# More unread matmuls around the first group of layer 1, and an earlier split of the dense input, in a three-layer interaction network

## The diff under test

Three things: `keep_busy` between the prologue and layer 1 of chunk 0 issues four matmuls, not two; one more is issued within the first group of chunk 0's layer 1, between the matmuls on z_hi and the wait for z_lo; and VectorE runs `split_dense` (two subtractions on 16 rows, whose results the tower reads) ahead of layer 1 of chunk 0, not ahead of the layer 0 that follows it. In its new place VectorE's `wait_ge(dense_high, 2)` stands ahead of the first product of chunk 0.

```diff
--- before.py
+++ after.py
@@ -69,7 +69,8 @@
 GATHERS_AT = {14: GATHERS}
 RING = 7
 
-WARM_BEFORE, WARM_BETWEEN = 4, 2
+
+WARM_BEFORE, WARM_BETWEEN, WARM_LOW = 4, 4, 1
 SPLIT_RING = 5
 
 LAG = 2
@@ -566,8 +567,6 @@
                             low(i, owed.pop(0), run)
                     if g == END0 + 1 and not first:
                         pool2(i - 1)
-                    if first and g == N1:
-                        split_dense()
                     product(c, g, run)
                     owed.append(g)
                     if len(owed) > LAG:
@@ -589,6 +588,7 @@
             for g in LAYER0:
                 product(Chunk(0), g, PROLOGUE)
             split_low(2)
+            split_dense()
             iteration(Chunk(0), first=True)
             with dve.Fori(1, CHUNKS - 1, 2) as i:
                 iteration(Chunk(i, 1))
@@ -756,7 +756,7 @@
 
         @block.tensor
         def _(pe):
-            def group(c, g, run=None):
+            def group(c, g, run=None, meanwhile=lambda: None):
                 layer, j, n, m = group_of(g, run)
                 i = c.n
                 acc = accs[(c.parity + (layer == 0 and run != PROLOGUE)) % 2]
@@ -780,6 +780,7 @@
                     half = [t for t in tiles if layer and t == LAST_TILE]
                     multiply([(w[0:k, split_tiles[layer, t], :], z_hi[0:k, r, t - j, :])
                               for t in tiles for w in ((w_lo,) if t in half else (w_lo, w_hi))], first, False)
+                    meanwhile()
                     lo_ready = {"V": z_lo_by_vector, "G": z_lo_by_gpsimd}[m]
                     pe.wait_ge(lo_ready, split_made(i, g, m, run))
                     final = multiply([(w_hi[0:k, split_tiles[layer, t], :], z_lo[0:k, r, t - j, :]) for t in tiles],
@@ -849,7 +850,10 @@
                     if g == END0 + 1:
                         pe.wait_ge(h2_ready, i * 2 + 2)
                         pe.wait_ge(direct1_ready, i + 1)
-                    group(c, g, run)
+                    if first and g == 0:
+                        group(c, g, run, meanwhile=lambda: keep_busy(WARM_LOW))
+                    else:
+                        group(c, g, run)
 
             def keep_busy(times):
```

## The computation

```python
e = jnp.stack([tbl_f[ids[:, f]] for f in range(39)], axis=1)   # 512 samples x 39 fields x 16
h = x = e
for i in range(3):                                            # W_i: (39, Fk, 128), Fk = 39, 64, 64
    out = relu(jnp.einsum('bfd,bgd,fgs->bsd', x, h, W[i]) + b[i][None, :, None])
    if i != 2: h, direct = out[:, :64], out[:, 64:]
    else:      direct = out
    outs.append(direct)
z = jnp.sum(jnp.concatenate(outs, axis=1), axis=-1)           # 512 x 256
h = jnp.concatenate([z, dense_ctx], axis=1)                   # 512 x 272
h = relu(h @ W_top1 + b_top1); h = relu(h @ W_top2 + b_top2); y = h @ W_top3
```

## The kernel as it stood

| | |
|---|---|
| median of 3 runs | 622.12 us (621.84 to 623.67) |
| the profiled execution's own time; its span | 625.67 us; 623.9 us |
| busy share of PE, DVE, ACT, POOL | 95%, 91%, 55%, 79% |
| chain that ended last | PE 93%, DMA 4%, POOL 1%, issue 1%, DVE 1% |
| GpSimd's subtraction for z_lo (POOL L443), mean of 144 | 2402 ns |
| idle time of PE: before L857; before the matmuls of L767 | 25.5 us; 0.7 (DVE), 2.2 (ACT z_hi), 1.2 (POOL z_lo) us |
| mean granted TensorE clock | 0.995 of full speed |

### One profiled run, no edit

One profiled execution on the slowest core, in us unless ns is written; L12 is line 12 of the kernel. 1 busy time (PEld: TensorE's weight loads), 2 busy tenths in 40 slices (PEclk: granted clock), 3 DMA queues, 4 the chain that ended last, 5 costly groups with the idle time before them and its releaser, 6 DMA issues.

```text
span 623.9 us, 7866 instructions
## 1 busy us (share of the span) xinstructions
PE 592.2 (95%) x2018; PEld 380.4 (61%) x2018; DVE 569.7 (91%) x540; ACT 341.2 (55%) x398; POOL 494.5 (79%) x310
## 2 busy tenths in 40 slices
PE   0379999999999999999999999999999999999998
PEld 0137575766667575766667575766657575766763
DVE  2279999999999999999999999999999999999771
ACT  1344664737465664737465664737455663737443
POOL 6638798989889898989889898989889898919460
PEclk9998999999999999999999999999999999999999
DMA  7485765536364654636364654635364654623000
GB/s 234 118 259 184 225 220 165 182 106 195 117 216 161 210 167 160 188 90 199 124 226 151 209 168 137 179 127 193 126 226 152 208 165 165 205 72 144 1 0 0
DMA packets 77767, 99.38 MB, mean 159 GB/s; under 512 B 28751, under 2 KB 32079, under 8 KB 77626
## 3 DMA queue, kind: packets, MB, share of 16 engines
q1 hardware_dynamic: 69676, 92.96, 45.8%
q10 hardware_dynamic: 2958, 4.99, 2.4%
q0 software_dynamic: 5120, 1.29, 1.9%
HBM read 97.93 MB, written 5.47 MB: 166 GB/s over the span
## 4 chain that ended last, share of the span: by engine, by line
PE 93%; DMA 4%; POOL 1%; issue 1%; DVE 1%; ACTq 0%; ACT 0%; SPq 0%; POOLq 0%; DVEq 0%
PE acc L767 90%; DMA x_tiles<-x_scratch 1%; PE z_psum L821 1%; DMA gathered_x<-table_dram,rows 1%; DMA x_scratch<-gathered_x 1%; POOL gathered_x L434 0%; DVE z L508 0%; DMA x_scratch<-x_scratch 0%; POOL z_lo L443 0%; ACTq L730 0%; PE z_psum L792 0%; PE z_psum L797 0%; ACT h L635 0%; ACT z_hi L623 0%; PE h L792 0%
## 5 line engine op out<-in xcount | busy, mean ns | idle before, releaser
L443 POOL TENSOR_TENSOR z_lo<-z,z_hi 128x1024 fp32r<-128x1024 f32 x144 | 341.4, 2402 | 58.2 <-ACT z_hi L623 55.4
L508 DVE TENSOR_TENSOR z<-x_tiles,h 128x1024 f32<-128x1024 f32 (+2 forms) x288 | 325.1, 1182 | 23.7 <-DMA x_tiles<-x_scratch 13.9
L767 PE MATMUL acc<-z,w_raw 128*128 128x512 f32 (+1 forms) x544 | 243.7, 596 | 0.7 <-DVE z L508 0.7
L623 ACT ACTIVATE z_hi<-z 128x1024 fp32r<-128x1024 f32 x144 | 152.6, 1059 | 142.4 <-DVE z L508 135.6
L767 PE MATMUL acc<-z_hi,w_lo 128*128 128x512 f32 x480 | 210.0, 437 | 2.2 <-ACT z_hi L623 2.2
L434 POOL DMA_INDIRECT gathered_x<-table_dram,rows x160 | 152.1, 951 | 50.5 <-issue 48.7
L767 PE MATMUL acc<-z_hi,w_hi 128*128 128x512 f32 x448 | 176.8, 395 | 0.0
L767 PEld LDWEIGHTS acc<-z,w_raw 128*128 128x128 f32 (+1 forms) x544 | 103.4, 191 | 114.3 <-issue 103.0
L767 PE MATMUL acc<-z_lo,w_hi 128*128 128x512 f32 x480 | 151.9, 398 | 1.2 <-POOL z_lo L443 1.2
L508 DVE TENSOR_TENSOR z_psum<-x_tiles,h 128x1024 f32<-128x1024 f32 x96 | 117.2, 1221 | 0.5
L518 DVE TENSOR_TENSOR z_lo<-z_psum,z_hi 128x1024 fp32r<-128x1024 f32 x96 | 115.0, 1216 | 0.3 <-ACT z_hi L623 0.2
(11 more groups left out here) (54 smaller groups left out, 78.6 us busy)
## 6 DMA issues: line engine op xcount, KB each, us to landing
x_tiles<-x_scratch SPq DMA_DIRECT2D x80, 512.0 KB, 5.4
x_tiles<-x_scratch SPq DMA_DIRECT2D x32, 1024.0 KB, 5.4
x_tiles<-x_scratch SPq DMA_DIRECT2D x16, 256.0 KB, 7.2
x_tiles<-x_scratch SPq DMA_DIRECT2D x32, 128.0 KB, 6.2
x_same_in<-x_scratch SPq DMA_DIRECT2D x47, 78.0 KB
x_scratch<-x_scratch SPq DMA_DIRECT2D x15, 234.0 KB
gathered_x<-table_dram,rows POOLq DMA_INDIRECT x160, 2.4
x_tiles<-w_split_dram ACTq DMA_DIRECT2D x1, 1152.0 KB, 5.6
```

What stands on the lines that cost most here:

```text
L443: nc.gpsimd.tensor_tensor(z_lo[0:k, q, 0:n, :], z[0:k, s, 0:n, :], z_hi[0:k, q, 0:n, :].bitcast(F32), ALU.subtract)\
L508: nc.vector.tensor_tensor(to, in0, h.unsqueeze(1).broadcast_to([k, n, COLS]), ALU.mult).then_inc(z_ready, 1)
L623: nc.scalar.activation(z_hi[0:k, q, 0:n, :], of, ACT.Copy)\
L767: final = nc.tensor.matmul(acc[:, :], w, of, start=(begins and u == 0), stop=(ends and u == len(pairs) - 1))
```

## A guess before measuring

TensorE was taken to set the end, waiting for nothing from 45.65 until the tower. Dip -3.05, split +0.13 and GpSimd +0.4 sum to -2.5 us, giving 619.6 us, range 618.8 to 621.9.

## Measured

Run time stayed within half a per cent, down by 0.24%.

| | before | changed |
|---|---|---|
| median of 15 runs | 623.67 us (621.84 to 625.02) | 621.62 us (620.36 to 623.91) |
| ratio, 95% interval | | 0.9976 (0.9964 to 0.9987) |
| span of the profiled execution | 623.9 us | 618.8 us |
| mean granted clock of that execution | 0.995 | 1.000 |
| TensorE's waits in the main part (L767), ACT z_hi / POOL z_lo / DVE z | 2.2 / 1.2 / 0.7 us | 0.5 / 0.5 / 0.8 us |

The account below looks back on a forecast made before the run.

Parts of the forecast that it names:

- What bounds the kernel there: Chunk 0's start: waits chain from the product at 40.82 to the matmul at 45.65; then TensorE waits for nothing until the tower.
- The waits and the unread matmuls: Between prologue and layer 1, and behind the high part: idle shrinks to 0.3 and 0.4 us, clock stays at 2.4 GHz.
- GpSimd would hold the fourth group and cost 0.4 us: Chunk 0's layer 1: GpSimd's back-to-back subtractions, 2.40 us each from 43.2, delay the fourth group's low part, costing 0.4 us.
- The sum for a launch: Whole change: -3.05 + 0.13 + 0.4 = -2.5 us, reaching the end at 619.6 us.
- the term of 3.05 us for the dip: TensorE's clock dip: 3.4 us lost, about 0.35 us of it ahead of 45.65 while idle; at most 3.05 us on the chain.
- The move of the split: VectorE's wait for h: two pieces of about 0.75 us replace 1.37 us, +0.13 us; time returns ahead of layer 0, unawaited.
- The strongest way to the other side: Short idle stretches still lower the clock, perhaps later; nothing gained, 0.13 us added: 622.3 us; no separate chance given.

## Looking back

### Why the prediction was right about the cause and wrong about the size

The main cause is shown: the time that the change saves is time that TensorE spent at half clock in layer 1 of chunk 0, 6.8 us of it in the traced launch, and the unread matmuls remove it. With them the clock was 1.0 in all 32 launches of the two kernels that had both sets (more between the prologue and layer 1, one within the first group); without them it fell in 62 of 64 launches. What follows layer 1 of chunk 0 kept its length (562.10 and 561.95 us). The earlier split is needed beside them: it takes away a wait that TensorE meets only once its clock stays up.

Point by point:

- **What bounds the kernel there.** It was said that TensorE, from the low part of the first group on, waits for nothing, so that lost clock goes straight to the end. Right: across eight traced launches of six kernels the rest of the span, from the layer 0 behind chunk 0's layer 1 on, was 561.95 to 562.35 us, whatever had happened before it.
- **The waits and the unread matmuls.** They were to leave 0.3 and 0.4 us of idle time and delay no real work. The trace has 0.49 and 0.34 us (0.84 and 0.35 in another launch), and the clock stays up. Right.
- **GpSimd would hold the fourth group and cost 0.4 us.** Right: the group waits for GpSimd's z_lo, and from its start to the next group's it takes 1.60 us, where it took 1.17 us before, so that the wait costs 0.43 us.
- **The sum for a launch.** It was 3.05 us for the dip at most, less 0.4 and 0.13 us: 2.5 us. The two profiled launches show a stretch between the prologue's relu and layer 0 of 22.41 us before and of 19.94 us after, 2.47 us less; with the 0.43 us for GpSimd, and none for the split, that makes 2.9 us for the dip. Another launch of each kernel gave 22.34 and 20.30 us, 2.04 us less.
- **The step that failed: the term of 3.05 us for the dip was read from one launch and taken for every launch.** The trace of the kernel before happened to be of a launch with a long dip (6.8 us at half clock, mean clock 0.995). Of 64 launches of that kernel only half were of this kind (32 at 0.994 or 0.995); 30 had a mean clock of 0.997, and 2 had none. The one trace at 0.997, of the changed kernel without the matmul in the first group, has a dip of 3.4 us and a stretch of 21.29 us. Against the mean of 19.94 and 20.30 us, a long dip costs 2.3 us and a short one 1.2 us; weighted by the 64 launches that gives an estimate of 1.7 us for the gain, where 2.5 us had been forecast. The two comparisons gave ratios of 0.9976 (0.9964 to 0.9987) and 0.9967 (0.9954 to 0.9980), which is 1.5 and 2.1 us. The forecast's would have been 619.6 / 622.12 = 0.9960, outside the first interval and inside the second.
- **What the spans add, and what they don't.** Mean spans of the kernel before were 621.55 us at 0.994 or 0.995, 620.80 us at 0.997 and 619.85 us at 1.0 (two launches), against 619.65 us for 20 launches of the changed kernel. The order is as it should be, but these are not all launches of one comparison: in the 47 of the first group of runs the two kinds of dip lie 1.0 us apart (621.71 and 620.68 us), in the 17 of the second not at all (621.14 and 621.14 us), and the changed kernel's own mean was 619.86 us in one comparison and 619.02 us in the other, always at full clock. Starts that differ by up to 3.2 us blur so small an effect.
- **Where the forecast time started from.** Of the 2.0 us between the forecast of 619.6 and the measured 621.62 us, 1.55 us are the level of the kernel before: its first three runs had a median of 622.12 us, all 15 one of 623.67 us.
- **Even a long dip doesn't always cost as much.** With only the split moved, the dip was as long (6.8 us) but began within the wait for z_hi; 0.9 us of it passed in a wait for GpSimd that TensorE had anyway, and the stretch was 21.59 us.
- **The move of the split.** It was said to cost 0.13 us on the chain and to give back time where nobody waits. Both parts missed. The cost differs by launch: the time from the relu to the first z_hi matmul was 3.88 us before (43.27 - 39.39), 3.88 us in one launch of the changed kernel (40.79 - 36.91) and 4.23 us in another. And VectorE is awaited ahead of layer 0 as soon as the clock stays up: with the unread matmuls alone, TensorE waited 0.58 us there for a product behind the split, the stretch took 20.69 us, and the ratio was 0.9993 (0.9981 to 1.0005). Moved alone, the split gave 0.9999 (0.9984 to 1.0014).
- **The strongest way to the other side**, a clock that falls in spite of the unread matmuls, didn't come in any of the 32 launches.

Why the same program dips long, short or not at all isn't settled by these runs. The Trainium skill, TensorE: Matmul & The Clock Gate, in its Part 1 on the clock gate, says that the monitor behind the gate is free-running and isn't reset when a kernel starts, so that a transition comes at another point of the same kernel from run to run. The measurements agree: one program gave three classes of mean clock, and in two launches of it the clock fell 5.5 and 5.4 us behind the relu, 0.5 and 0.3 us into the same wait for z_lo.

Of the 5.1 us between the two profiled spans, 2.48 us lie ahead of the prologue's relu and have nothing to do with the change. One and the same program had this relu at 39.39 us in one launch and at 36.19 us in another.

### What to carry to other kernels

A dip of the clock in one trace is a sample: look at the mean clock of many launches before its length is put into a sum, and count what part of it falls on waits that are there anyway. Compare two traces part by part between fixed marks, since a start that waits for loads can move by more than the change is worth. When one engine gets faster, ask again who it meets next: work that was free on VectorE (1.4 us of split) held TensorE up by 0.58 us once TensorE kept its clock.

### What the runs showed of the hardware

- The half-clock time came in two sizes in the traces, 6.8 to 6.9 us (three launches) and 3.4 us (one), and the mean clocks of 64 launches, 0.994 to 0.995, 0.997 and 1.0, fit these two sizes and none (6.8 and 3.4 us at half clock in some 620 us give 0.9945 and 0.9973).
- Short waits with real work between them were enough: 2.2 us and 1.2 us of idle time, 1.2 us apart, brought the clock down in 62 of 64 launches; 1.2 us with 0.6 us ahead of it still did in 4 of 12, while one launch kept its clock through 2.64 us. Idle stretches of 0.5 to 0.8 and 0.3 us never did, in 32 launches. The idle times are those of the traced launches.
